# GNN layer 1: ScalarE takes every second unit's normalisation; softmax with fewer and finer steps

## The chip, the cores and the metric

One Trainium2 chip, one of its cores. The kernel is one launch on that core. The metric is the device time of an execution in microseconds; the kernel before has a median of 4487.82 us in three runs (4478.18 to 4491.72). Engines: TensorE is PE, VectorE is DVE, ScalarE is ACT, GpSimd is POOL, SyncE is SP (it only issues transfers here).

## The reference, cut to what matters

Two graph networks over 50000 nodes and 50000 edges, edges sorted by destination, features of 128.

```python
h = jnp.maximum(_layernorm(x), 0.0)
x = x + L0_gnn(h, src, dst, ...)      # three layers: agg = segment_sum(h[src], dst); agg = (agg + h) * inv
                                      # h = relu(_layernorm(agg @ W + b, g, be)); the third without norm and relu
h = jnp.maximum(_layernorm(x), 0.0)
x = x + L1_gnn(h, ...)                # two transformer_conv with rel_t_enc = cos(rel_t * Wt + bt) in the edge features
# transformer_conv, four heads:
alpha = einsum('ehc,ehc->eh', q[dst], k[src] + e) / sqrt(C)
expa = exp(alpha - segment_max(alpha, dst)[dst])
attn = expa / (segment_sum(expa, dst)[dst] + 1e-16)
out = segment_sum(attn * (v[src] + e), dst) + x @ Wskip + bskip
```

## The kernel before, in words

Edges lie in 128 partitions of 392 (EC) consecutive edges each. A **unit** is seven columns of that layout (J = 7), so 896 edges; NU = 56 units make a pass. `build` (line 2467) runs eleven stages with a barrier between them: index, first, sage 1, sage 2, resid, score 0, softmax, weighted, score 1, softmax, scatter.

`sage_phase` (line 868) is one GNN layer. Per unit u, POOL gathers seven columns of rows by index into R (L921; eight slots, GB). DVE adds them up along the edge order (`scan`, L1016) and forms X = R * lastf + L (L1029). ACT squares X into SQ (L1126); DVE sums the squares (L1079) and forms the variance ve (L1082); ACT takes the square root sd (L1140); DVE the reciprocal rs (L1090). Then X is multiplied by rs per row, `normalise`. In layer 1 (`embed` is true) DVE does this with one instruction for the unit (L1094), in layer 2 ACT does it with seven, one per column, with the column of rs as a scale (L1147). PE transposes X into psA (L1242), ACT drains it as hT with relu (L1155), PE multiplies by the weights (L1255), ACT drains O (L1164), SP stores it.

Layer 1 also makes the edge features. DVE computes angles (L1057 to L1061), ACT takes the sine into EA (`encode`, L1181, in another table than the square root, so every two units the table changes once each way), PE transposes EA (L1267), ACT drains eaT (L1189), PE multiplies by st.we (L1279), ACT drains E in four pieces (L1198, pairs 0 to 3), SP stores both halves of E (L962). E has XB = 4 slots.

The order on each engine is written out by hand, one iteration k for each unit (lines 1097 ff. for DVE, 1204 ff. for ACT, 1270 ff. for PE). ACT in iteration k of layer 1: hT of unit k-4, eaT, O of k-5, E pieces 0 and 1, squares of k, then for odd k square root of k-1 and sine of k-1, for even k the two the other way round, then E pieces 2 and 3. PE in iteration k: transposes of X of k-3, the first half of the edge products of k-4, the node products of k-4, the second half, transposes of EA of k-3. The semaphore nm counts normalised units, and PE's transposes wait for it. The chain hT, transposes, eaT, edge products, E goes back and forth between ACT and PE.

`score_phase` (line 1716) gathers H (L1753), and DVE, ACT and PE compute the scores alpha. DVE starts with `fill` (L1803), which waits for q_end.

`softmax_phase` (line 2350) has no loop over units: alpha is 128 x 4 heads x 392, all on DVE but one exponential (L2445, ACT) and two small products (PE). It builds masks, scans forward and backward for the segment's maximum, exchanges edge values over partitions, corrects, subtracts, takes the exponential, scans sums forward, zeroes all but segment ends, scans backward, exchanges, corrects, adds 1e-16, and multiplies by the reciprocal. Every step waits for the one before (`Chain.link`).

Of the kernel before, what the change touches and what calls it, by code (L numbers as in the profile page):

```python
# [10 lines left out]
ALU = mybir.AluOpType  # L11
ACT = mybir.ActivationFunctionType
AX = mybir.AxisListType

P = 128
# [6 lines left out]
BIG = 1.0e38  # L22
# [17 lines left out]
class Chain:  # L40
# [12 lines left out]
    def link(self, ins):  # L53
        self.mark(ins)
        self.wait()
# [812 lines left out]
def sage_phase(nc, st, layer, table, self_e, out_t):  # L868
# [3 lines left out]
    embed = layer == 1  # L872
    width = W0COLS if embed else P
    slots = 1 if embed else 2
    LB, OB, NB, AHEAD, EB, XB, VB = 4, 4, 4, 3, 4, 4, 4
    names = (["fence", "step", "own", "xe", "sq", "ve", "sd", "rs", "nm", "tp", "ht", "y", "o", "tail", "rel", "ang", "tenc", "etp",
              "ea", "ey", "eo", "o2", "tx"]
             + [f"rs{k}" for k in range(GB)] + [f"{n}{k}" for n in ("ld", "st", "sx", "lv") for k in range(4)] + [f"{n}{k}" for n, c in (("ms", EB), ("es", XB)) for k in range(c)])
    s = fresh_semaphores(nc, st, names + [f"fix_{n}" for n in ["c", "fence", "step", "sd", "ve", "nm", "tp", "ht", "y", "o", "tx"]])
# [8 lines left out]
    with ExitStack() as ctx:  # L888
# [19 lines left out]
        wide = lambda ap: ap.rearrange("p (j d) -> p j d", d=P)  # L908
        per_row = lambda ap: ap.unsqueeze(2).broadcast_to([P, J, P])
        affine = 0 if layer == 1 else 2  # L910

        @block.gpsimd
        def _(pool):
# [79 lines left out]
        def _(dve):  # L993
# [91 lines left out]

            def inverse(u):
                dve.wait_ge(s["sd"], u + 1)
                if not embed and u >= 2:
                    dve.wait_ge(s["nm"], u - 1)
                nc.vector.reciprocal(rs[:, u % 2, :], sd[:, u % 2, :]).then_inc(s["rs"], 1)  # L1090
                dve.wait_ge(s["rs"], u + 1)

# [4 lines left out]
            for k in range(NU + 6):  # L1097
                if not embed and 2 <= k < NU + 2:
                    inverse(k - 2)
                if k < NU:  # L1100
                    sums(k)
                if not embed and k >= 6:
                    with_x(k - 6)
                if 1 <= k <= NU:
                    variance(k - 1)
                    own.wait()
                if embed and 2 <= k < NU + 2:
                    inverse(k - 2)
                if 1 <= k <= NU:
                    variance_of_mean(k - 1)  # L1110
                if embed and 2 <= k < NU + 2:
                    normalise(k - 2)
                    dve.wait_ge(s["nm"], k - 1)
                if embed and k < NU:
                    angles(k)
            nc.vector.tensor_copy(st.tail[:, :], R[:, (NU - 1) % GB, J - 1, 0:P]).then_inc(s["tail"], 1)
# [4 lines left out]
        def _(act):  # L1121
# [20 lines left out]
            def normalise(u):  # L1142
                act.wait_ge(s["rs"], u + 1)
                act.wait_ge(s["sq"], u + 1)
                for j in range(J):
                    x = X[:, u % NB, j * P:(j + 1) * P]
                    ins = act.activation(x, x, ACT.Copy, scale=rs[:, u % 2, j:j + 1])  # L1147
                ins.then_inc(s["nm"], 1)

            def features(u):  # L1150
                for h, (lo, n) in enumerate(HALVES):
# [52 lines left out]
            for k in range(NU + 5):  # L1204
                if 4 <= k < NU + 4:
                    features(k - 4)
                    if embed:
                        edge_features(k - 4)
                if k >= 5:
                    products_out(k - 5)  # L1210
                    if not embed:
                        scaled_products_out(k - 5)
                if embed and 4 <= k < NU + 4:
                    edge_products_out(k - 4, (0, 1))
                if not embed and 2 <= k < NU + 2:
                    normalise(k - 2)
                if k < NU:
                    squares(k)
                if not embed and k + 1 < NU:
                    own_rows(k + 1)  # L1220
                if 1 <= k <= NU:
                    if not embed:
                        deviation(k - 1)
                    elif k % 2:
                        deviation(k - 1)
                        encode(k - 1)
                    else:
                        encode(k - 1)
                        deviation(k - 1)
                if embed and 4 <= k < NU + 4:  # L1230
                    edge_products_out(k - 4, (2, 3))
# [2 lines left out]
        @block.tensor  # L1234
        def _(pe):
            def transposes(u):
                pe.wait_ge(s["nm"], u + 1)
                for h, (lo, n) in enumerate(HALVES):
                    if u >= 1:
                        pe.wait_ge(s["ht"], 2 * (u - 1) + h + 1)  # L1240
                    for j in range(n):
                        ins = nc.tensor.transpose(psA[:, h, j * P:(j + 1) * P],  # L1242
                                                  X[:, u % NB, (lo + j) * P:(lo + j + 1) * P], st.ident[:, :])
                    ins.then_inc(s["tp"], 1)
# [471 lines left out]
def score_phase(nc, st, conv, table, qe):  # L1716
# [12 lines left out]
    with ExitStack() as ctx:  # L1729
# [55 lines left out]
        def _(dve):  # L1785
# [42 lines left out]
            def scores(v):  # L1828
# [7 lines left out]
                    st.alpha[:, :, u * J:(u + 1) * J].rearrange("p h t -> p t h"),  # L1836
                    dots[:, v % 2, :].rearrange("p (t h) -> p t h", h=HEADS), scale, None, ALU.mult))

            for k in range(NU + 1):
                cols = fill(k) if k < NU else iter(())  # L1840
                next(cols, None)
# [508 lines left out]
def softmax_phase(nc, st):  # L2350
# [4 lines left out]
    with ExitStack() as ctx:  # L2355
# [5 lines left out]
        top = sb("top", [P, 2, H])  # L2361
        both = sb("both", [P, 2, 2 * H])
        part = sb("part", [P, 2 * H])
        pen_in = sb("pen_in", [P, 2, EC])
        out_of = sb("out_of", [P, 2, EC])
        first_only, ends_here = sb("first_only", [P, EC]), sb("ends_here", [P, EC])
        block = ctx.enter_context(nc.Block())
        inside = (st.in_first, st.in_last)

        @block.vector  # L2370
        def _(dve):
            own = Chain(dve, s["step"])
            link = own.link

            for side in range(2):
                link(nc.vector.tensor_scalar(pen_in[:, side, :], inside[side][:, :], BIG, -BIG,
                                             ALU.mult, ALU.add))
                link(nc.vector.tensor_scalar(out_of[:, side, :], inside[side][:, :], -1.0, 1.0,
                                             ALU.mult, ALU.add))

            link(nc.vector.tensor_tensor(first_only[:, :], st.in_first[:, :], out_of[:, 1, :], ALU.mult))
            link(nc.vector.tensor_tensor(out_of[:, 0, :], out_of[:, 0, :], out_of[:, 1, :], ALU.mult))
            link(nc.vector.tensor_scalar(ends_here[:, :], st.contn[:, :], -1.0, 1.0, ALU.mult, ALU.add))
            only_in = (first_only[:, :], st.in_last[:, :])

            for h in range(H):
                link(nc.vector.tensor_tensor_scan(fwd[:, h, :], st.pen[:, :], st.alpha[:, h, :], -BIG,
# [18 lines left out]
                                             ALU.max))  # L2406
            for h in range(H):
                for side in range(2):
                    link(nc.vector.scalar_tensor_tensor(seg[:, h, :], pen_in[:, side, :], top[:, side, h:h + 1],
                                                        seg[:, h, :], ALU.add, ALU.max))  # L2410
            link(nc.vector.tensor_tensor(st.alpha[:, :, :], st.alpha[:, :, :], seg[:, :, :], ALU.subtract))
            nc.vector.memset(part[:, :], 0.0).then_inc(s["x"], 1)
            dve.wait_ge(s["x"], 1)
            dve.wait_ge(s["e"], 1)
            for h in range(H):
                link(nc.vector.tensor_tensor_scan(fwd[:, h, :], st.cont[:, :], st.alpha[:, h, :], 0.0,
                                                  ALU.mult, ALU.add))

            link(nc.vector.tensor_tensor(fwd[:, :, :], fwd[:, :, :],
                                         ends_here[:, :].unsqueeze(1).broadcast_to([P, H, EC]), ALU.mult))  # L2420
            for h in range(H):
                link(nc.vector.tensor_tensor_scan(seg[:, h, ::-1], st.contn[:, ::-1], fwd[:, h, ::-1], 0.0,
                                                  ALU.mult, ALU.add))
            link(nc.vector.tensor_scalar(part[:, 0:H], seg[:, :, 0], 1.0, None, ALU.mult))

            link(nc.vector.tensor_scalar(part[:, H:2 * H], seg[:, :, EC - 1], st.two_ended[:, 0:1], None,
# [1 line left out]
            nc.vector.memset(both[:, :, :], 0.0).then_inc(s["t"], 1)  # L2428
            dve.wait_ge(s["t"], 1)
            dve.wait_ge(s["u"], 1)  # L2430
            link(nc.vector.tensor_copy(top[:, :, :].rearrange("p s h -> p (s h)"), st.psB[:, 0, 0:2 * H]))
            link(nc.vector.tensor_tensor(seg[:, :, :], seg[:, :, :],
                                         out_of[:, 0, :].unsqueeze(1).broadcast_to([P, H, EC]), ALU.mult))
            for h in range(H):
                for side in range(2):
                    link(nc.vector.scalar_tensor_tensor(seg[:, h, :], only_in[side], top[:, side, h:h + 1],
                                                        seg[:, h, :], ALU.mult, ALU.add))
            link(nc.vector.tensor_scalar(seg[:, :, :], seg[:, :, :], 1e-16, None, ALU.add))
            link(nc.vector.reciprocal(fwd[:, :, :], seg[:, :, :]))
            link(nc.vector.tensor_tensor(st.alpha[:, :, :], st.alpha[:, :, :], fwd[:, :, :], ALU.mult))  # L2440

        @block.scalar
        def _(act):
            act.wait_ge(s["x"], 1)
            act.activation(st.alpha[:, :, :], st.alpha[:, :, :], ACT.Exp).then_inc(s["e"], 1)  # L2445

        @block.tensor
        def _(pe):
# [18 lines left out]
def build(nc, a, out):  # L2467
# [23 lines left out]
    with ExitStack() as ctx:  # L2491
# [4 lines left out]
        st.dstf, st.ew, st.rel, st.lastf = (sb(n, [P, EC]) for n in ("dstf", "ew", "rel", "lastf"))  # L2496
        st.cont, st.contn, st.pen, st.penn = (sb(n, [P, EC]) for n in ("cont", "contn", "pen", "penn"))
        st.in_first, st.in_last = sb("in_first", [P, EC]), sb("in_last", [P, EC])
        st.inv_e, st.eps_e, st.last_inv = sb("inv_e", [P, EC]), sb("eps_e", [P, EC]), sb("last_inv", [P, EC])
        st.aux = sb("aux", [P, EC, W0COLS - P])  # L2500
        st.alpha = sb("alpha", [P, HEADS, EC])
# [70 lines left out]
```

## Time and profile before

| | |
|---|---|
| median of three runs | 4487.82 us (4478.18 to 4491.72) |
| the profiled execution | 4496.66 us, its span 4494.8 us |
| busy in the span | PE 69%, DVE 75%, ACT 49%, POOL 61% |
| mean granted clock of PE | 0.802 |
| layer 1 (sage 1), first gather to the first of layer 2 | 773.0 to 1352.2 us; gathers 773.0 to 1289.3 |
| layer 2, gathers | 1352.2 to 1865.7 us |
| score 0, gathers of H | 2484.3 to 2975.6 us |
| first softmax, the last instruction on DVE starts | 3063.74 us; first load of the stage behind it 3066.35 us |
| second softmax, from its first instruction to its last on DVE | 3882.77 to 3946.01 us |

All times from the trace are microseconds from the start of the span. A duration is that of one instruction; instructions of one engine that don't wait for each other overlap a little, so the distance between two starts is what an instruction costs its engine.

### The profile page before, as it was taken

To read this page: it belongs to the slowest core of one execution; us is meant where nothing else is said; L and a number is where in the kernel's file an instruction comes from. 1 tells how busy PE (TensorE), PEld (TensorE's weight loads), DVE (VectorE), ACT (ScalarE), POOL (GpSimd) and SP (SyncE) were. 2 spreads that over 40 slices of the span, in tenths; PEclk is the share of its full clock that TensorE was granted. 3 is DMA by queue.
4 is the path that set the end of the run, shared out by engine and by line. 5 is a ranking of instruction groups with operands and counts; after the bars stand their busy time and mean duration, and the time that the engine had idled before them with its cause. 6 is when DMAs were issued, how large, how long until landed. Compare 5 with 4: busy or idle time off the path is not lost. (4 is left out here: it accounts for less than half of the span.)

```text
span 4494.8 us, 54167 instructions
## 1 busy us (share of the span) xinstructions
PE 3088.4 (69%) x13816; PEld 2035.7 (45%) x13816; DVE 3391.8 (75%) x8722; ACT 2224.8 (49%) x5811; POOL 2762.2 (61%) x2813
## 2 busy tenths in 40 slices
PE   7257776688873666648878688755767887466663
PEld 2145555466662444424444344434554444244441
DVE  9878886899966777668786577779976777775552
ACT  8257776688875888847776011102431111044441
POOL 0077775777747777477775777730017777257776
PEclk9689998899995666667888778877987788688886
DMA  5067776899976889769998566637985666287772
GB/s 153 25 203 253 252 257 215 248 326 323 332 250 216 299 297 302 263 233 358 358 351 306 179 206 209 210 116 266 374 309 183 212 205 212 83 302 255 254 254 83
DMA packets 523629, 1093.75 MB, mean 243 GB/s; under 512 B 144144, under 2 KB 248408, under 8 KB 522735
## 3 DMA queue, kind: packets, MB, share of 16 engines
q1 hardware_dynamic: 432406, 906.28, 59.2%
q0 software_dynamic: 90912, 184.01, 13.5%
q8 instruction: 112, 1.84, 0.2%
q14 instruction: 199, 1.62, 0.1%
HBM read 544.99 MB, written 583.13 MB: 251 GB/s over the span
## 5 line engine op out<-in xcount | busy, mean ns | idle before, releaser
L1884 PE MATMUL psB<-w,hsT 128*128 128x256 f32 x1568 | 565.3, 487 | 0.0
L1859 ACT ACTIVATE hsT<-psA 128x512 f32<-128x512 f32 x224 | 113.5, 542 | 906.7 <-PE psA L1870 897.6
L2112 POOL DMA_INDIRECT out<-C,node_i x392 | 387.5, 989 | 230.1 <-DVE C L2181 116.1
L921 POOL DMA_INDIRECT R<-t,src_i x392 | 398.2, 1016 | 148.1 <-issue 147.8
L683 POOL DMA_INDIRECT R<-in_x,xidx_i x392 | 394.0, 1005 | 141.4 <-issue 141.4
L921 POOL DMA_INDIRECT R<-t,gl_i x392 | 395.3, 1008 | 126.6 <-issue 126.3
L1430 POOL DMA_INDIRECT R<-t,gl_i x392 | 389.0, 992 | 126.7 <-issue 126.7
L1753 POOL DMA_INDIRECT H<-hx,gl_i x392 | 373.1, 952 | 119.5 <-issue 119.5
L1753 POOL DMA_INDIRECT H<-c,gl_i x392 | 372.9, 951 | 119.5 <-issue 119.2
L1884 PEld LDWEIGHTS psB<-w,hsT 128*128 128x128 f32 x1568 | 319.7, 230 | 145.4 <-issue 83.7
L1016 DVE SCALAR_TENSOR_TENSOR R<-R,cont 128x128 f32<-128x128 f32 x782 | 274.6, 351 | 100.0 <-DMA R<-t,gl_i 74.8
L1821 DVE TENSOR_TENSOR psB<-psB,E 128x256 f32<-128x256 f32 x448 | 176.6, 394 | 186.5 <-PE psB L1884 186.3
L1255 PE MATMUL psB<-w,hT 128*128 128x128 f32 x1568 | 310.3, 354 | 0.0
L1870 PE MATMUL psA<-ident,H 128*128 128x128 f32 x784 | 137.3, 328 | 220.8 <-DMA H<-hx,gl_i 113.3
L1255 PEld LDWEIGHTS psB<-w,hT 128*128 128x128 f32 x1568 | 257.6, 247 | 59.8 <-issue 57.8
L1627 PE MATMUL psB<-w,hT 128*128 128x256 f32 x784 | 284.4, 490 | 0.0
L1242 PE MATMUL psA<-ident,X 128*128 128x128 f32 x784 | 146.4, 342 | 191.2 <-ACT hT L1155 107.1
L856 PE MATMUL psB<-w,hT 128*128 128x128 f32 x1568 | 241.6, 296 | 0.0
L1803 DVE COPY_PREDICATED Q<-goes_on_i,Q 128x128 f32<-128x128 int32 x782 | 235.0, 301 | 8.6 <-issue 0.5
L1926 POOL DMA_INDIRECT cap<-R,cap_i x14 | 13.9, 994 | 356.8 <-DVE C L2008 356.8
L1870 PEld LDWEIGHTS psA<-ident,H 128*128 128x128 f32 x784 | 111.5, 170 | 255.1 <-DMA H<-hx,gl_i 127.3
L843 PE MATMUL psA<-ident,X 128*128 128x128 f32 x784 | 113.5, 287 | 162.2 <-DVE X L760 162.1
(419 smaller groups left out, 8250.6 us busy)
## 6 DMA issues: line engine op xcount, KB each, us to landing
sums<-R SPq DMA_DIRECT2D x224, 448.0 KB, 4.8
t<-O SPq DMA_DIRECT2D x112, 448.0 KB, 4.5
edge_emb<-E SPq DMA_DIRECT2D x112, 448.0 KB, 4.8
E<-edge_emb SPq DMA_DIRECT2D x112, 448.0 KB, 5.1
vj<-V SPq DMA_DIRECT2D x112, 448.0 KB
V<-vj SPq DMA_DIRECT2D x112, 448.0 KB, 6.8
t<-O SPq DMA_DIRECT2D x56, 462.0 KB, 2.8
xe<-R SPq DMA_DIRECT2D x56, 448.0 KB, 4.2
```

The source lines that it names most:

```text
L683: nc.gpsimd.indirect_dma_start(R[:, u % ring, j, :], None, x[:, :], bass.IndirectOffsetOnAxis(st.xidx_i[:, t:t + 1], 0)).then_inc(rows_in[ ...
L856: ins = nc.tensor.matmul(bank[:, j * P:(j + 1) * P], hT[:, i % 2, (lo + j) * P:(lo + j + 1) * P], st.w[0][:, :], start=False, stop=(j == n ...
L921: nc.gpsimd.indirect_dma_start(R[:, u % GB, j, :], None, table[:, :], bass.IndirectOffsetOnAxis(index[:, t:t + 1], 0)).then_inc(rows_in[u ...
L1016: own.mark(nc.vector.scalar_tensor_tensor(row, before, st.cont[:, t:t + 1], row, ALU.mult, ALU.add))
L1255: ins = nc.tensor.matmul(bank[:, j * P:(j + 1) * P], hT[:, u % 2, (lo + j) * P:(lo + j + 1) * P], st.w[layer][:, :], start=False, stop=(j ...
L1430: nc.gpsimd.indirect_dma_start(R[:, u % GB, j, :], None, st.t2[:, :], bass.IndirectOffsetOnAxis(st.gl_i[:, t:t + 1], 0)).then_inc(rows_in[ ...
L1627: ins = nc.tensor.matmul(bank[:, j * 2 * P:(j + 1) * 2 * P], hT[:, u % 2, (lo + j) * P:(lo + j + 1) * P], st.w4[:, 0, 2 * P:4 * P], start= ...
L1753: nc.gpsimd.indirect_dma_start(H[:, v % KB, j, :], None, table[:, :], bass.IndirectOffsetOnAxis(st.gl_i[:, t:t + 1], 0)).then_inc(rows_in[ ...
L1803: ins = nc.vector.copy_predicated(Q[:, v % QB, j, :], st.goes_on_i[:, t:t + 1].broadcast_to([P, P]), after)
L1870: ins = nc.tensor.transpose(psA[:, 2 * (v % 2) + h, j * P:(j + 1) * P], H[:, v % KB, lo + j, :], st.ident[:, :])
L1884: ins = nc.tensor.matmul(bank[:, j * 2 * P:(j + 1) * 2 * P], hsT[:, v % 2, (lo + j) * P:(lo + j + 1) * P], st.w4[:, conv, 0:2 * P], start= ...
L2112: nc.gpsimd.indirect_dma_start(out[:, :], bass.IndirectOffsetOnAxis(st.node_i[:, t:t + 1], 0), C[:, u % OB, j * P:(j + 1) * P], None, boun ...
```

## The change

In layer 1 DVE still normalises the units with even u; those with odd u are normalised by ACT by columns, as in layer 2, in iteration u + 2 between squares and square root. ACT signals on a semaphore of its own, na; `turns` counts an engine's units. In layer 2 ACT still does all units. The reciprocal of layer 2 now waits for one unit's multiplies more. E has three slots instead of four, which frees the space for masks that outlive a stage.

In softmax the masks are built once, at the start of the first score stage; subtraction and exponential go head by head; the backward scan takes the maximum over the running sums and so needs no mask of segment ends; 1e-16 is added in two other instructions.

```diff
-    LB, OB, NB, AHEAD, EB, XB, VB = 4, 4, 4, 3, 4, 4, 4
+    LB, OB, NB, AHEAD, EB, XB, VB = 4, 4, 4, 3, 4, 3, 4
+        def by_act(u):
+            return not embed or u % 2 == 1
+        def turns(u):
+            return u // 2 + 1 if embed else u + 1
...
             def inverse(u):
                 dve.wait_ge(s["sd"], u + 1)
-                if not embed and u >= 2:
-                    dve.wait_ge(s["nm"], u - 1)
+                if u >= 2 and by_act(u):
+                    dve.wait_ge(s["na"], turns(u) - 1)
...
-                if embed and 2 <= k < NU + 2:
+                if 2 <= k < NU + 2 and not by_act(k - 2):
                     normalise(k - 2)
-                    dve.wait_ge(s["nm"], k - 1)
+                    dve.wait_ge(s["nm"], turns(k - 2))
...
                 if k < NU:
                     squares(k)
+                if embed and 2 <= k < NU + 2 and by_act(k - 2):
+                    normalise(k - 2)
...
-                pe.wait_ge(s["nm"], u + 1)
+                pe.wait_ge(s["na" if by_act(u) else "nm"], turns(u))
...
+            def masks():
+                for side, inside in enumerate((st.in_first, st.in_last)):
+                    own.link(nc.vector.tensor_scalar(st.pen_in[:, side, :], inside[:, :], BIG, -BIG, ALU.mult, ALU.add))
+                own.link(nc.vector.tensor_scalar(st.in_neither[:, :], st.in_last[:, :], -1.0, 1.0, ALU.mult, ALU.add))
+                own.link(nc.vector.tensor_tensor(st.first_only[:, :], st.in_first[:, :], st.in_neither[:, :], ALU.mult))
+                own.link(nc.vector.tensor_tensor(st.in_neither[:, :], st.in_neither[:, :], st.first_only[:, :],
+                                                 ALU.subtract))
+            if conv == 0:
+                masks()
...
-            link(nc.vector.tensor_tensor(st.alpha[:, :, :], st.alpha[:, :, :], seg[:, :, :], ALU.subtract))
-            nc.vector.memset(part[:, :], 0.0).then_inc(s["x"], 1)
-            dve.wait_ge(s["x"], 1)
-            dve.wait_ge(s["e"], 1)
+                nc.vector.tensor_tensor(st.alpha[:, h, :], st.alpha[:, h, :], seg[:, h, :], ALU.subtract
+                                        ).then_inc(s["x"], 1)
+            dve.wait_ge(s["x"], H)
             for h in range(H):
+                dve.wait_ge(s["e"], h + 1)
                 link(nc.vector.tensor_tensor_scan(fwd[:, h, :], st.cont[:, :], st.alpha[:, h, :], 0.0,
                                                   ALU.mult, ALU.add))
-            link(nc.vector.tensor_tensor(fwd[:, :, :], fwd[:, :, :],
-                                         ends_here[:, :].unsqueeze(1).broadcast_to([P, H, EC]), ALU.mult))
-            for h in range(H):
                 link(nc.vector.tensor_tensor_scan(seg[:, h, ::-1], st.contn[:, ::-1], fwd[:, h, ::-1], 0.0,
-                                                  ALU.mult, ALU.add))
+                                                  ALU.mult, ALU.max))
...
-            link(nc.vector.tensor_copy(top[:, :, :].rearrange("p s h -> p (s h)"), st.psB[:, 0, 0:2 * H]))
-            link(nc.vector.tensor_tensor(seg[:, :, :], seg[:, :, :],
-                                         out_of[:, 0, :].unsqueeze(1).broadcast_to([P, H, EC]), ALU.mult))
+            link(nc.vector.tensor_scalar(top[:, :, :].rearrange("p s h -> p (s h)"), st.psB[:, 0, 0:2 * H], 1e-16, None,
+                                         ALU.add))
+            link(nc.vector.scalar_tensor_tensor(seg[:, :, :], seg[:, :, :], 1e-16,
+                                                st.in_neither[:, :].unsqueeze(1).broadcast_to([P, H, EC]),
+                                                ALU.add, ALU.mult))
...
-            link(nc.vector.tensor_scalar(seg[:, :, :], seg[:, :, :], 1e-16, None, ALU.add))
...
-            act.wait_ge(s["x"], 1)
-            act.activation(st.alpha[:, :, :], st.alpha[:, :, :], ACT.Exp).then_inc(s["e"], 1)
+            for h in range(H):
+                act.wait_ge(s["x"], h + 1)
+                act.activation(st.alpha[:, h, :], st.alpha[:, h, :], ACT.Exp).then_inc(s["e"], 1)
```

## Rows read from the trace of the kernel before

**Rows 1.** Stretches of layer 1: us, busy (instructions), PEclk, DMA share, GB/s

```profile
900.00:1200.00 300.00, 256.87 (x1424) 197.04 (x1424) 285.02 (x785) 254.96 (x456) 230.78 (x228) 0.96 1.02 327
1009.18:1018.36 9.18, 7.02 (x33) 5.12 (x32) 8.76 (x25) 7.35 (x15) 7.05 (x8) 0.81 1.01 334
```

**Rows 2.** Timeline of DVE, layer 1: start us, us, engine line op out<-in xcount

```profile
999.89 0.62 DVE L1057 TENSOR_TENSOR ang<-rel,wt 128x448 f32<-128x448 f32 x1
...
1007.95 1.08 DVE L1094 TENSOR_TENSOR X<-X,rs 128x896 f32<-128x896 f32 x1
1009.07 0.62 DVE L1057 TENSOR_TENSOR ang<-rel,wt 128x448 f32<-128x448 f32 x1
```

**Rows 3.** Who waited for whom, 900 to 1200 us: total us, times, longest

```profile
PE psA L1242 <- ACT hT L1155: 42.9, 33, 2.2
ACT E L1198 <- PE psB L1279: 18.3, 41, 1.1
ACT SQ L1126 <- DVE X L1029: 15.6, 21, 1.1
...
ACT sd L1140 <- DVE ve L1082: 7.3, 16, 0.5
```

**Rows 4.** Timeline of ACT, layer 1

```profile
1001.03 1.34 ACT L1155 ACTIVATE hT<-psA,gb 128x512 f32<-128x512 f32 x2
...
1005.01 0.60 ACT L1198 ACTIVATE E<-psB 128x512 f32<-128x512 f32 x1 [0.21 <-PE psB L1279]
...
1008.06 0.21 ACT L1140 ACTIVATE sd<-ve 128x7 f32<-128x7 f32 x1 [0.48 <-DVE ve L1082]
...
1010.80 1.35 ACT L1155 ACTIVATE hT<-psA,gb 128x512 f32<-128x512 f32 x2
...
1016.28 0.60 ACT L1198 ACTIVATE E<-psB 128x512 f32<-128x512 f32 x1 [0.76 <-PE psB L1279]
1016.77 0.94 ACT L1126 ACTIVATE SQ<-X 128x896 f32<-128x896 f32 x1
1017.61 0.57 ACT L1181 ACTIVATE EA<-ang 128x448 f32<-128x448 f32 x1
```

**Rows 5.** Timeline of ACT, layer 2: the multiplies by columns

```profile
1604.73 2.17 ACT L1147 ACTIVATE X<-X,rs 128x128 f32<-128x128 f32 x7
```

**Rows 6.** Timeline of ACT, tail of layer 1

```profile
1314.10 1.35 ACT L1155 ACTIVATE hT<-psA,gb 128x512 f32<-128x512 f32 x2
...
1322.30 1.35 ACT L1155 ACTIVATE hT<-psA,gb 128x512 f32<-128x512 f32 x2
```

**Rows 7.** Transfers of tile E, 990 to 1030 us

```profile
DMA to landing us min/median/max: 4.2/5.0/6.0
```

**Rows 8.** Timeline of DVE, second softmax

```profile
3882.77 0.36 DVE L2376 TENSOR_SCALAR pen_in<-in_first 128x392 f32<-128x392 f32 x1 [2.52 <-PEq L2532]
...
3885.97 0.97 DVE L2387 TENSOR_TENSOR_SCAN fwd<-pen,alpha 128x392 f32<-128x392 f32 x1
...
3906.31 5.26 DVE L2409 SCALAR_TENSOR_TENSOR seg<-pen_in,top,seg 128x392 f32<-128x392 f32 x8
...
3915.18 4.00 DVE L2416 TENSOR_TENSOR_SCAN fwd<-cont,alpha 128x392 f32<-128x392 f32 x4 [1.65 <-ACT alpha L2445]
3919.21 1.79 DVE L2419 TENSOR_TENSOR fwd<-fwd,ends_here 128x1568 f32<-128x1568 f32 x1
...
3935.01 0.98 DVE L2438 TENSOR_SCALAR seg<-seg 128x1568 f32<-128x1568 f32 x1
```

**Rows 9.** Timeline of DVE, start of the first score stage

```profile
2488.99 0.30 DVE L1803 COPY_PREDICATED Q<-goes_on_i,q_end 128x128 f32<-128x128 int32 x1 [20.55 <-DMA q_end<-q1e,end_i]
```

**Rows 10.** Line 1753, gathers of the first score stage: ns min/median/max, first and last start

```profile
L1753 POOL DMA_INDIRECT H<-hx,gl_i x392: 940/944/1066, 2484.3 to 2975.6; - x196
```

**Rows 11.** Timelines of DVE and POOL, layer 2

```profile
1495.52 1.09 DVE L1043 TENSOR_TENSOR X<-R,lastf 128x896 f32<-128x896 f32 x1
...
1496.03 1.40 POOL L921 DMA_INDIRECT R<-t,gl_i  x1 [0.30 <-issue]
```

More of the change, by code:

```diff
@@ L874, in sage_phase @@
     slots = 1 if embed else 2
-    LB, OB, NB, AHEAD, EB, XB, VB = 4, 4, 4, 3, 4, 4, 4
-    names = (["fence", "step", "own", "xe", "sq", "ve", "sd", "rs", "nm", "tp", "ht", "y", "o", "tail", "rel", "ang", "tenc", "etp",
+    LB, OB, NB, AHEAD, EB, XB, VB = 4, 4, 4, 3, 4, 3, 4
+    names = (["fence", "step", "own", "xe", "sq", "ve", "sd", "rs", "nm", "na", "tp", "ht", "y", "o", "tail", "rel", "ang", "tenc", "etp",
               "ea", "ey", "eo", "o2", "tx"]
@@ L1147, in normalise @@
                     ins = act.activation(x, x, ACT.Copy, scale=rs[:, u % 2, j:j + 1])
-                ins.then_inc(s["nm"], 1)
+                ins.then_inc(s["na"], 1)
             def features(u):
@@ L2363, in softmax_phase @@
         part = sb("part", [P, 2 * H])
-        pen_in = sb("pen_in", [P, 2, EC])
-        out_of = sb("out_of", [P, 2, EC])
-        first_only, ends_here = sb("first_only", [P, EC]), sb("ends_here", [P, EC])
         block = ctx.enter_context(nc.Block())
-        inside = (st.in_first, st.in_last)
         @block.vector
@@ L2373, in _ @@
             link = own.link
-            for side in range(2):
-                link(nc.vector.tensor_scalar(pen_in[:, side, :], inside[side][:, :], BIG, -BIG,
-                                             ALU.mult, ALU.add))
[L2378 to L2384, printed above, removed]
+            only_in = (st.first_only[:, :], st.in_last[:, :])
             for h in range(H):
@@ L2408, in _ @@
                 for side in range(2):
-                    link(nc.vector.scalar_tensor_tensor(seg[:, h, :], pen_in[:, side, :], top[:, side, h:h + 1],
+                    link(nc.vector.scalar_tensor_tensor(seg[:, h, :], st.pen_in[:, side, :], top[:, side, h:h + 1],
                                                         seg[:, h, :], ALU.add, ALU.max))
-            link(nc.vector.tensor_tensor(st.alpha[:, :, :], st.alpha[:, :, :], seg[:, :, :], ALU.subtract))
-            nc.vector.memset(part[:, :], 0.0).then_inc(s["x"], 1)
-            dve.wait_ge(s["x"], 1)
-            dve.wait_ge(s["e"], 1)
+                nc.vector.tensor_tensor(st.alpha[:, h, :], st.alpha[:, h, :], seg[:, h, :], ALU.subtract
+                                        ).then_inc(s["x"], 1)
+            dve.wait_ge(s["x"], H)
             for h in range(H):
+                dve.wait_ge(s["e"], h + 1)
                 link(nc.vector.tensor_tensor_scan(fwd[:, h, :], st.cont[:, :], st.alpha[:, h, :], 0.0,
                                                   ALU.mult, ALU.add))
-            link(nc.vector.tensor_tensor(fwd[:, :, :], fwd[:, :, :],
-                                         ends_here[:, :].unsqueeze(1).broadcast_to([P, H, EC]), ALU.mult))
-            for h in range(H):
                 link(nc.vector.tensor_tensor_scan(seg[:, h, ::-1], st.contn[:, ::-1], fwd[:, h, ::-1], 0.0,
-                                                  ALU.mult, ALU.add))
+                                                  ALU.mult, ALU.max))
             link(nc.vector.tensor_scalar(part[:, 0:H], seg[:, :, 0], 1.0, None, ALU.mult))
@@ L2498, in build @@
         st.in_first, st.in_last = sb("in_first", [P, EC]), sb("in_last", [P, EC])
+        st.pen_in, st.first_only, st.in_neither = (
+            sb("pen_in", [P, 2, EC]), sb("first_only", [P, EC]), sb("in_neither", [P, EC]))
         st.inv_e, st.eps_e, st.last_inv = sb("inv_e", [P, EC]), sb("eps_e", [P, EC]), sb("last_inv", [P, EC])
```

## The prediction

> **What bounds the kernel now.** The busy table and the stretches by stage (table ahead) came first. No engine is busy throughout, so each part of the change is judged in its own stage: GNN layer 1 from 773 to 1352 us, and the two softmax stages, where only the vector engine (DVE) works for most of the time. Differences within 0.3% (13.5 us) are about what a measurement of this kernel can't tell from no change.
>
> Then layer 1 in its steady part, 900 to 1200 us. [rows 1] is the granted clock of TensorE (PE) there, [rows 2] is DVE's timeline. DVE runs without a gap: the angle multiply L1057 starts at 999.89 and again at 1009.07, so one unit takes 9.18 us, and 56 units are the layer. The multiply by rs, L1094, holds DVE from 1007.95 to 1009.07, 1.12 us. At first sight every second one removed would give 0.56 us per unit.
>
> Who would be late next? [rows 3] are the waits in the same stretch, 300/9.18 = 32.7 units. ScalarE (ACT) waits for DVE 15.6 + 7.3 = 22.9 us, 0.70 us per unit, and for PE 18.3 us, 0.56 per unit. So ACT has only 0.70 us per unit that a slower DVE leaves it; the rest is a chain that it forms with PE. [rows 4] is that chain on ACT's timeline. PE can transpose a unit only after hT (L1155) has drained the bank before, and ACT can drain E (L1198) only after PE has multiplied. PE is idle for 42.9 us in this stretch, up to 2.2 at a time, until such an hT comes [rows 3]. ACT is thus nearly as full as DVE although its busy share is lower.
>
> **The change, part by part.**
>
> (a) DVE in layer 1: 28 multiplies go, 28 x 1.12 = 31 us of DVE, or 8.06 us in an odd unit and 9.18 in an even one, 8.62 on average. This counts only down to the pace of whoever is next.
>
> (b) ACT in layer 1: 28 x 7 column multiplies come. Layer 2 has the same instruction: seven take 2.17 us, the last one's 0.43 overlapping the next [rows 5], so (2.17 - 0.43)/6 = 0.29 each and 2.04 us for a unit. They are put between squares (L1126) and the square root (L1140) of an odd iteration. Behind them on ACT's queue are the square root, the table load and sine for EA, two drains of E, and then the next unit's hT, for which PE waits. No other table is needed: layer 2's copies with a pointer scale load none.
>
> ACT's loop if it never waits for DVE, from [rows 4]: hT to the second E 1001.03 to 1005.01, 3.98; E to squares 1016.28 to 1016.77, 0.49; squares 0.85 (1016.77 to 1017.61); multiplies 2.04; square root to next hT 1008.06 to 1010.80, 2.74. An odd iteration is 10.10 us. An even one is bounded by the ACT and PE chain that the layer's tail shows with DVE finished: hT at 1314.10 and 1322.30, 8.20 [rows 6]. Together 18.30, or 9.15 per unit, already the present 9.18.
>
> On top come the drops of PE's clock. From 1009.18 to 1018.36 the granted clock is 0.81 [rows 1]: 38% of the stretch, 3.5 us, at 1.2 in place of 2.4 GHz, after PE had sat idle for 2.2 us. The second E of that iteration starts at 1016.28, not at 1010.80 + 3.98 = 1014.78, so ACT loses 1.5 us. Now DVE's slack absorbs it; when ACT sets the pace, it is lost. Over 900 to 1200 the clock is 0.96, so 8% or 24 us at the low level, seven drops in 16.3 pairs: 0.64 us per pair. That makes 18.94, or 9.47 per unit. The other way, from the waits: a pair takes 18.36 now, less 1.40 of waits for DVE, plus 2.04, is 19.00, or 9.50, and somewhat less because instructions that don't wait overlap by 0.1 us. I take 9.45. Over the 50 units of the steady part: 50 x (9.45 - 9.18) = +13.5. Two hiccups of 1.3 us that DVE now takes from late gathers vanish under ACT's lag: -2.6. Layer 1: **+11 us**. Bounds: 9.15 minus a little below (no drops, -4), every pair with a drop above (18.30 + 1.5 = 19.80, 9.90, +33).
>
> The tail adds nothing: unit 55's multiplies fall in the iteration that starts at 1314.10, after which ACT has idle time while PE multiplies. In that iteration no squares, root or sine are left.
>
> (c) XB from 4 to 3: E's slot is reused a unit earlier. The store of E lands in 4.2 to 6.0 us [rows 7]; it is issued one iteration after the drain, and the slot is wanted again two iterations later, some 18 us. Nothing, covered by about 12 us; if SP were that late, the wait would be on ACT in front of E. SP's queue has no step that moves.
>
> (d) Layer 2: the reciprocal of unit u now waits for the multiplies of u-1, where it waited for those of u-2. It also waits for the square root of u, which ACT issues behind the multiplies of u-1. Nothing.
>
> (e) Softmax, twice, all on DVE's own chain, read in the second [rows 8]. The seven mask instructions go: 3882.77 to 3885.97, 3.20 us. The subtraction of the maximum was one instruction, then a memset, then the exponential on ACT, until the scans start: from the end of L2409 at 3911.57 to 3915.18, 3.6. Now there are four subtractions among the other work and the exponentials run under them. Four pieces cost between 1.8 (no fixed cost, L2419 has the same shape as one) and 2.6 (0.66 each, the pace of L2409's pieces, 5.26 for eight), I take 2.1: -1.5. The multiply by ends_here, 1.79 + 0.04: -1.83, because the backward scan takes a maximum, of the same length. The add of 1e-16, 0.98 + 0.03: -1.01, folded into the neighbours. One two-input multiply becomes one with a scalar, +0.05. Sum -7.5 per softmax, **-15 us** (-13.5 to -16). Nothing runs beside it that could become the bound.
>
> (f) The masks are now built once, at the start of the first score stage, five instructions of 0.4 to 0.6, 2.4 us. DVE waits there for 20.6 us, until q_end has landed at 2488.99 [rows 9]; hidden, or +2.4 without that cover.
>
> Sum: -15 + 11 = **-4 us**. The profiled execution took 4496.66 (span 4494.8 and 1.9 around it), 8.8 above the median of the three runs, 4487.82. Forecast 4492.7 against the first, 4484 against the second.
>
> **The rivals.**
>
> 1. *The gathers set the pace, layer 1 gets faster.* Seven gathers need 7 x (0.94 + 0.30) = 8.7 us, and the 392 of the score stage start within 491.3 us, 8.77 per unit [rows 10]. In layer 1 they are slowed: in layer 2 the gather that starts at 1496.03 takes 1.40, not 0.94, and ends 0.82 after DVE's two-input multiply L1043 ends at 1496.61 [rows 11]. Fewer such multiplies, fewer such delays. The Trainium skill (SBUF — State Buffer, on the port pair that VectorE and GpSimd share) says that a VectorE instruction with two SBUF inputs locks out a GpSimd one that reads SBUF, and that ScalarE takes part in no such lock; by that rule the trace agrees, and layer 1's gathers gain. If ACT's drops stay hidden too, the pace is about 9.05: 50 x -0.13 - 2.6 = -9, in all -24, 4464. Against it: ACT's loop above.
> 2. *Layer 1 doesn't move.* ACT's loop at 9.15 fits in DVE's old pace, and the transfers hold that pace: their engines' share is 1.02 over this stretch [rows 1]. Then -15 in all: 4473. Against it: the share is 1.02 at 327 GB/s and 1.01 at 334 GB/s [rows 1], so it doesn't say that nothing more goes in, and it does nothing for ACT's own loop.
> 3. *The clock drops in every pair.* The multiplies stretch PE's idle time before an even hT: PE is idle 2.2 us when two hT lie 9.77 apart (1001.03 to 1010.80 in [rows 4]), so 2.5 when they lie 10.10 apart. If each pair has its drop, 9.90 per unit: +36 - 2.6 = +33, in all +18, 4506, slower. It decides from 87% of the pairs (9.80 per unit); seven of 16 have it now.
> 4. *It does less than it says:* layer 1 as forecast, softmax's subtractions not hidden, masks in the open: -15 becomes -10, 4489. Small.
>
> **How the numbers follow.** Forecast 0.43 (its own range 4478 to 4491), rival 1 0.22, rival 2 0.17, rival 3 0.13, rival 4 0.05. Faster by over 0.3% means below 4474.3: rival 1, most of rival 2: 0.34. Slower, above 4501.3: most of rival 3, 0.12. Within: 0.54. The range takes in rival 1 and most of rival 3: 4462 to 4502.
>
> **What would show it.** In layer 1: DVE with gaps, ended by ACT's square root (L1140's result); ACT without waits on DVE's X; hT of ACT some 18.9 us apart per pair, 10.1 and more behind the odd one; about ten us more from the first gather to the end of the layer, and PE waiting longer for hT. Ten or more drops of the clock. In softmax: scans right behind the last subtraction, and 7.5 us less from the last score to the first load of the stage behind. Wrong would be: ACT still waiting for DVE's X in layer 1 (then 1 or 2), or the mean clock there far below 0.96 (then 3).

## The result and the profile after

The changed kernel took 4492.2 us in the median of 20 runs, the kernel before 4485.0 in 20 runs beside them. The ratio is 1.002, 95% interval 1.0012 to 1.0028: about 7 us more (5 to 13 by the interval), inside what was called no change, where 4 us less were forecast. The profiled execution has a span of 4495.6 us. The busy table of the changed kernel with one group of the page, the gathers of layer 1, and then the stretches view for 900 to 1200 us (us, then busy time and count of PE, PEld, DVE, ACT, POOL, then PEclk, DMA share, GB/s):

```profile
PE 3098.6 (69%) x13816; PEld 2041.9 (45%) x13816; DVE 3356.1 (75%) x8685; ACT 2278.7 (51%) x6013; POOL 2769.7 (62%) x2813
L928 POOL DMA_INDIRECT R<-t,src_i x392 | 411.2, 1049 | 148.1 <-issue 148.1
```

```profile
900.00:1200.00 300.00, 251.56 (x1367) 191.56 (x1368) 259.75 (x735) 272.90 (x543) 232.63 (x222) 0.94 0.99 311
```

The last line answers to [rows 1]: 222 instructions of POOL, all of them gathers, a granted clock of 0.94 for 0.96 and 311 GB/s. Where layer 1 starts and ends shows in the first and last starts of its gathers and of layer 2's (view of the line L928; count, shortest, median and longest in ns, then the starts):

```profile
L928 POOL DMA_INDIRECT R<-t,src_i x392: 940/947/2325, 771.3 to 1300.8; - x196
L928 POOL DMA_INDIRECT R<-t,gl_i x392: 940/944/1826, 1372.7 to 1887.0; - x196
```

From the first start of each: layer 1 takes 1372.7 - 771.3 = 601.4 us. In the kernel before the same two gathers start at 773.0 and 1352.2: 579.2. So layer 1 lost **22.2 us**. Softmax is measured as the prediction asked, from the last score on DVE to the first load of the stage behind. The second softmax, before and then after:

```profile
3880.05 0.20 DVE L1835 TENSOR_SCALAR alpha<-dots 128x28 f32<-128x28 f32 x1
3948.62 0.32 SPq L2129 DMA_DIRECT2D V<-vj  x1
```

```profile
3888.99 0.20 DVE L1844 TENSOR_SCALAR alpha<-dots 128x28 f32<-128x28 f32 x1
3949.58 0.32 SPq L2149 DMA_DIRECT2D V<-vj  x1
```

That is 68.57 us before and 60.59 after, 7.98 less; the first softmax went from 68.77 to 60.58, 8.19 less. Together softmax gives back **16.2 us**. From the stage's first instruction on DVE on it is 7.6 us in the first and 7.4 in the second. The other 0.6 us each time lie ahead of that instruction, for which DVE now waits 1.95 us in place of 2.5. 22.2 - 16.2 = 6.0, where the medians differ by 7.2. The two profiled spans differ by only 0.8 us: the stages outside layer 1 and softmax vary by a few us between executions of the same code. From the first gather of layer 2 to the first of the score, for one, they took 1124.6 to 1133.3 us in the thirteen traces.

What layer 1 waits for now (engine, buffer and line <- releaser: us, count, longest), over 900 to 1200 us:

```profile
PE psA L1251 <- ACT hT L1162: 49.0, 32, 2.5
ACT E L1205 <- PE psB L1288: 23.7, 46, 1.1
DVE gl_i L1006 <- DMA R<-t,src_i: 11.4, 10, 3.0
DVE rs L1097 <- ACT sd L1147: 8.1, 14, 1.0
DVE ang L1064 <- ACT EA L1188: 4.9, 10, 0.5
```

ACT's wait for DVE's X, 15.6 us in [rows 3], is gone. DVE now waits, for gathers and for ACT's square root and sine. ACT's timeline (start, duration, instruction, [idle before it <- what ended it]) shows the pace:

```profile
1034.65 1.35 ACT L1162 ACTIVATE hT<-psA,gb 128x512 f32<-128x512 f32 x2
1038.77 0.60 ACT L1205 ACTIVATE E<-psB 128x512 f32<-128x512 f32 x1 [1.04 <-PE psB L1288]
1040.23 0.60 ACT L1205 ACTIVATE E<-psB 128x512 f32<-128x512 f32 x1 [0.86 <-PE psB L1288]
1040.72 0.94 ACT L1133 ACTIVATE SQ<-X 128x896 f32<-128x896 f32 x1
1044.45 1.35 ACT L1162 ACTIVATE hT<-psA,gb 128x512 f32<-128x512 f32 x2
1048.43 0.60 ACT L1205 ACTIVATE E<-psB 128x512 f32<-128x512 f32 x1 [0.21 <-PE psB L1288]
1048.92 0.94 ACT L1133 ACTIVATE SQ<-X 128x896 f32<-128x896 f32 x1
1049.76 2.14 ACT L1154 ACTIVATE X<-X,rs 128x128 f32<-128x128 f32 x7
1051.81 0.19 ACT L1147 ACTIVATE sd<-ve 128x7 f32<-128x7 f32 x1
1054.54 1.35 ACT L1162 ACTIVATE hT<-psA,gb 128x512 f32<-128x512 f32 x2
```

The odd iteration, with the seven multiplies of L1154, lasts 1054.54 - 1044.45 = 10.09 us, the even one ahead of it 9.80. Where the clock does not fall the even one takes 8.20. PE's timeline says which:

```profile
1035.58 1.03 PE L1251 MATMUL psA<-ident,X 128*128 128x128 f32 x7 [2.48 <-ACT hT L1162]
1036.63 3.57 PE L1288 MATMUL psB<-we,eaT 128*128 128x256 f32 x8
1045.37 1.02 PE L1251 MATMUL psA<-ident,X 128*128 128x128 f32 x7 [0.58 <-ACT hT L1162]
1046.43 1.97 PE L1288 MATMUL psB<-we,eaT 128*128 128x256 f32 x8
```

After an idle time of 2.48 us the eight products L1288 take 3.57 us, one iteration later 1.97. The granted clock is 0.83 between the first two hT and 1.00 between the next two: in the first stretch it is at 1.2 GHz for 3.4 us, and the second E comes 5.58 us behind its hT in place of 3.98, 1.6 later. That happened in two of three pairs of units, and in a steady rhythm, two pairs with a fall and one without, from 862 to 1289 us. That makes 16 falls of 3.4 us (54 us at the low level), where the kernel before had 10 (34 us). The stage's first 70 and last 50 us, which are not steady, are left out of both counts.

The softmax, second time, DVE; the lines answer to [rows 8]:

```profile
3911.65 1.29 DVE L2416 SCALAR_TENSOR_TENSOR seg<-pen_in,top,seg 128x392 f32<-128x392 f32 x2
3912.97 0.57 DVE L2418 TENSOR_TENSOR alpha<-alpha,seg 128x392 f32<-128x392 f32 x1
3918.37 0.57 DVE L2418 TENSOR_TENSOR alpha<-alpha,seg 128x392 f32<-128x392 f32 x1
3918.97 0.97 DVE L2423 TENSOR_TENSOR_SCAN fwd<-cont,alpha 128x392 f32<-128x392 f32 x1
```

The last subtraction ends at 3918.94 and the first scan starts at 3918.97. The exponentials run on ACT in four pieces, three under DVE's work ahead of it and the last under that scan:

```profile
3918.97 0.53 ACT L2450 ACTIVATE alpha<-alpha 128x392 f32<-128x392 f32 x1 [1.27 <-DVE alpha L2418]
```

### The profile page after: what moved, and what is told of

Same layout as the page of the kernel before. It is cut to its first block and busy times, and to the rows that moved or that the text cites. A ratio compares the mean times of both kernels' runs of the same rounds, so it can differ in the third digit from the quotient of the medians.

```text
span 4495.6 us, 54340 instructions
## 1 busy us (share of the span) xinstructions
PE 3098.6 (69%) x13816; PEld 2041.9 (45%) x13816; DVE 3356.1 (75%) x8685; ACT 2278.7 (51%) x6013; POOL 2769.7 (62%) x2813
## 5 line engine op out<-in xcount | busy, mean ns | idle before, releaser
L928 POOL DMA_INDIRECT R<-t,src_i x392 | 411.2, 1049 | 148.1 <-issue 148.1
L928 POOL DMA_INDIRECT R<-t,gl_i x392 | 396.1, 1011 | 126.6 <-issue 126.6
```

What stands on the lines that cost most here:

```text
L928: nc.gpsimd.indirect_dma_start(R[:, u % GB, j, :], None, table[:, :], bass.IndirectOffsetOnAxis(index[:, t:t + 1], 0)).then_inc(rows_in[u ...
```

## The experiments

Each was timed beside the kernel before, five to twelve executions of it unless said otherwise; the interval is the 95% interval of the ratio. The pace of layer 1 is the mean distance between the hT of neighbouring units over 45 units of the one profiled execution; its length and the falls are counted as above. The kernel before: 9.19 us, 579.2 us, 10 falls; changed: 9.66, 601.4, 16.

| run | ratio to before (95%) | pace, us | layer 1, us | falls |
|---|---|---|---|---|
| e1_softmax_only | 0.9973 (0.9958 to 0.9988) | 9.21 | 578.5 | 11 |
| e2_act_only | 1.0053 (1.0033 to 1.0073) | 9.66 | 602.9 | 16 |
| e3_fill_gap | 0.9995 (0.9981 to 1.0009) | 9.29 | 585.6 | 2 |
| e7_fill_old_order | 0.9965 (0.9951 to 0.9979) | 9.21 | 578.1 | 1 |
| e9_fill_less | one execution, 4506.7 us, beside 4485.6 before | 9.69 | 603.4 | 17 |
| e4_quarter | 0.9957 (0.9942 to 0.9971) | 9.27 | 580.5 | 10 |
| e6_all_act | 1.0084 (1.0065 to 1.0103) | 10.24 | 631.4 | 7 |
| e5_halves | 0.9948 (0.9927 to 0.9969) | 8.96 | 565.9 | 1 |
| e8_two_columns | 0.9953 (0.9937 to 0.9969) | 9.38 | 584.4 | 5 |
| e10_changed_again | 1.0013 (1.0004 to 1.0022) | 9.65 | 600.9 | 16 |
| e11_halves_again | 0.9944 (0.993 to 0.9957) | 9.08 | 570.8 | 2 |

**The two halves of the change, alone.** In the first the changed kernel gives layer 1 back to DVE, with three slots of E; in the second only layer 1 is changed, with four slots.

```diff
 e1:  def by_act(u):
-        return not embed or u % 2 == 1
+        return not embed
      def turns(u):
-        return u // 2 + 1 if embed else u + 1
+        return u + 1
 e2:  before.py with the change's lines in sage_phase, but XB = 4
```

> The change without its part in layer 1: DVE normalises all units there again; E keeps three slots, softmax is the new one. My theory (ScalarE's loop in layer 1 costs 22 us, softmax gives 15): layer 1, from its first gather to layer 2's, takes 579 us as before, the run is 15 us shorter than the kernel before (ratio 0.9967), and the mean pace of hT is 9.19 us. Rival (three slots of E, or the later waits, cost the time in layer 1): layer 1 stays near 590 to 601 us and the run is about equal to the kernel before or slower.

> The kernel before with the layer 1 part alone, and four slots for E. My theory: layer 1 takes 601 us as in the changed kernel, the run is 22 us longer than before (ratio 1.005). Rival (three slots of E are to blame): layer 1 near 579 to 590 us, ratio 1.000 to 1.002.

The softmax alone gained 0.27% (12 us of 4500, the interval 5 to 19), layer 1 alone lost 0.53% (24 us, 15 to 33). Their sum is +12 us; the change measured 7 (5 to 13), so within the intervals nothing is left over. Layer 1 of e2 is that of the changed kernel with four slots, and of e1 that of before with three: XB costs nothing that shows (602.9 beside 601.4 us, 578.5 beside 579.2).

**Is it the clock?** PE's idle time ahead of an even hT is filled with transposes of the identity into columns of a bank that nobody reads then. The signal y of the node products moves behind them; ACT drains that O only in its next iteration, and its distances between hT without a fall stay 10.09 and 8.20 us.

```diff
+        FILL = 14
...
-                    ins.then_inc(s["y"], 1)
+                    if not (embed and u % 2 and h):
+                        ins.then_inc(s["y"], 1)
...
+                if embed and k % 2 and k >= 5:
+                    for _ in range(FILL):
+                        ins = nc.tensor.transpose(psB[:, 1, 3 * P:4 * P], st.ident[:, :], st.ident[:, :])
+                    ins.then_inc(s["y"], 1)
```

e7 is the same with FILL = 10 on top of e1, where DVE sets the pace; e9 has FILL = 4 in the changed kernel.

> The changed kernel with 14 transposes of the identity more on TensorE after each odd iteration of layer 1, into columns that nobody reads; they fill 1.9 of the 2.5 us in which it waits for hT. My theory (half of the loss is TensorE's clock, which falls in two of three pairs): the clock stays at 1.0 in layer 1, each pair takes 18.3 us instead of 19.35, hT comes every 9.15 to 9.2 us, layer 1 takes about 576 to 580 us, the run is 15 us below the kernel before. Rival A (the clock is a symptom, ScalarE or the gathers are late anyway): the pace stays near 9.6 and layer 1 near 600 us. Rival B (the gathers and DVE hold a higher floor): 9.3 to 9.4, layer 1 585 to 590 us.

> As the softmax part alone (DVE normalises all units), with ten idle-filling transposes on TensorE after each odd iteration, so that its clock doesn't fall in layer 1 either. My theory: there DVE sets the pace at 9.18 and covers ScalarE's loss by the clock, so nothing changes: pace 9.18 to 9.22, layer 1 578 us, ratio to the kernel before 0.997. Rival (the falls of the clock cost time in the kernel before as well): pace 9.0, layer 1 570 us, ratio 0.995.

> As the run with the filled gap, with four transposes instead of fourteen, so that TensorE is idle 2.0 us behind an odd iteration instead of 2.5 (changed kernel) and about 0.9 (fourteen). My theory: ScalarE's pair stays 18.3 us plus 1.6 for each fall of the clock; with less idle time the clock falls in fewer pairs than the two of three of the changed kernel, about one of three: pace 9.4, layer 1 590 us. If the length of the idle time above 1 us made no difference: 9.65 and 601 us as in the changed kernel. If any filling sufficed: 9.2 to 9.3, 580 to 586 us.

PE's timeline, waits and stretch of e3:

```profile
1044.35 1.69 PE L1308 MATMUL psB<-ident 128*128 128x128 f32 x14
1046.99 1.02 PE L1252 MATMUL psA<-ident,X 128*128 128x128 f32 x7 [0.95 <-ACT hT L1163]
1048.04 1.97 PE L1290 MATMUL psB<-we,eaT 128*128 128x256 f32 x8
```

```profile
PE psA L1252 <- ACT hT L1163: 28.6, 33, 2.5
DVE gl_i L1007 <- DMA R<-t,src_i: 23.6, 16, 3.3
```

```profile
900.00:1200.00 300.00, 271.24 (x1639) 214.93 (x1639) 263.56 (x756) 283.02 (x564) 231.42 (x226) 0.99 1.01 322
```

With 0.95 us of idle time left the products take 1.97 us in the even iteration too, the clock is 0.99, and layer 1 is 601.4 - 585.6 = 15.8 us shorter. So about 16 of the 22 us are the falls, by the traces. 14 falls fewer at 1.6 us each would be 22; what kept it at 16 comes below. The times agree, less sharply: the ratio went from 1.0020 to 0.9995, 11 us. The profiled execution of e3 was its fastest, 4479.9 us beside a median of 4496.5.

The expectation was still missed: 576 to 580 us and 15 us below the kernel before were its theory, 585.6 us and 2 us below came, the numbers of its rival B (a floor held by the gathers and DVE). The trace bears the rival out. POOL and ACT in e3:

```profile
POOL R L929 <- issue: 68.9, 226, 0.3
```

```profile
1059.92 0.95 ACT L1134 ACTIVATE SQ<-X 128x896 f32<-128x896 f32 x1 [1.01 <-DVE X L1037]
```

No pause of POOL between two gathers of layer 1 was longer than 0.32 us, here or in any other run. So its 226 gathers in 300 us came without a hold-up by the others: 300/226 x 7 = 9.29 us per unit, and 9.29 is the pace of e3. ACT's loop, 18.29 us per pair or 9.15 per unit, catches up with the gathers and is held up again and again: three odd iterations took 11.61, 11.10 and 11.40 us, the first with the wait shown, after DVE had waited 2.69 us for a gather; two of the three are followed by the two falls that are left. This is read from the trace; no run changed the gathers alone. In the changed kernel the gathers make 222 in 300 us, 9.46 per unit, still quicker than ACT's 9.66, and no distance between two hT in the steady part is above 10.10 us. e9 shows the same cover: DVE waited 27.8 us for gathers there, more than in e3, and no distance of hT is above 10.10 either.

In e7 the falls go too and layer 1 stays (578.1 and 578.5 us). Its stretch, and ACT's wait for DVE:

```profile
900.00:1200.00 300.00, 264.35 (x1596) 208.83 (x1596) 285.72 (x778) 256.39 (x456) 230.74 (x228) 1.00 1.03 326
```

```profile
ACT SQ L1134 <- DVE X L1037: 25.2, 33, 1.1
```

The same falls cost nothing where ACT has slack, as the prediction had it. e9 was to show whether fewer falls come when the idle time ends up at 2.0 us, shorter than in the kernel before. They did not get fewer:

```profile
1049.72 0.60 PE L1308 MATMUL psB<-ident 128*128 128x128 f32 x4
1052.37 1.02 PE L1252 MATMUL psA<-ident,X 128*128 128x128 f32 x7 [2.04 <-ACT hT L1163]
```

17 falls with 2.0 us of idle time at a pace of 9.69, 10 with up to 2.2 us at 9.19 in the kernel before. The theory (9.4 and 590 us) was wrong, and the length of the idle time alone does not say how often the clock falls. Its one execution stands for the count of falls and the pace; no ratio is drawn from it.

**How much of it by ACT.** Every fourth unit, and all.

```diff
 e4:
-            return not embed or u % 2 == 1
+            return not embed or u % 4 == 1
 (turns counts them; inverse(u) waits for na of unit u - 2 if ACT had it)
 e6:
-            return not embed or u % 2 == 1
+            return True
```

> The changed kernel, but in layer 1 ScalarE normalises only every fourth unit (u % 4 == 1), the other three are DVE's. My theory: ScalarE's loop over four units is 10.09 + 3 x 8.2 = 34.7 us plus about one fall of the clock, 1.6, so 9.07 per unit; DVE needs 8.90. Pace 9.0 to 9.1, layer 1 568 to 575 us, ratio to the kernel before 0.994 to 0.996. Rival (a unit on ScalarE costs its 2 us wherever slack there is): pace 9.4, ratio near 0.999. Rival (nothing gained below DVE's old pace): 9.2, ratio 0.997.

> The changed kernel with all units of layer 1 normalised by ScalarE, the suspected cost doubled. My theory: every iteration is 10.09 us on ScalarE, DVE has 8.06; TensorE is idle 2.5 us each time; with two falls of the clock in three iterations 10.09 + 1.07 = 11.15, with one in three 10.6. Layer 1 650 to 680 us, ratio 1.012 to 1.019. If the clock plays no part: 10.1 per unit, layer 1 625 us, ratio 1.007. Rival (gathers or DVE were what set 9.67 in the changed kernel): below 10, ratio under 1.003.

ACT in e6:

```profile
1120.91 1.35 ACT L1162 ACTIVATE hT<-psA,gb 128x512 f32<-128x512 f32 x2
1131.00 1.35 ACT L1162 ACTIVATE hT<-psA,gb 128x512 f32<-128x512 f32 x2
```

10.09 us for every unit, but about 11.2 in one of seven or eight, those with a fall. The sum of the ACT loop stands for every unit; the falls were expected in one to two of three iterations and came much more rarely, so the ratio, 1.0084, lies between the case without the clock (1.007) and the theory (1.012 to 1.019). PE is idle for about 2.5 us in each of these iterations: again not the idle time alone. With a quarter of the units the ratio is as expected (0.9957), but the pace, 9.27 for 9.0 to 9.1, and the length, 580.5 for 568 to 575 us, are not. POOL made 228 gathers in the 300 us, 9.21 per unit, and DVE waited 12.1 us for them, so the floor of e3 is the likely cause; no run tried it.

**The same work in equal portions.** Instead of every second unit whole, ACT takes columns 4 to 6 of every unit (e5; e8 takes 5 and 6): six column multiplies per pair for the seven of the change. DVE's instruction gets shorter for it. The reciprocal of unit u waits for ACT's columns of unit u - 2, and in e8 PE waits for both engines ahead of the second half.

```diff
+        DC = 4
...
             def normalise(u):          # DVE
-                nc.vector.tensor_tensor(wide(X[:, u % NB, :]), wide(X[:, u % NB, :]), per_row(rs[:, u % 2, :]),
+                x = wide(X[:, u % NB, :])[:, 0:DC, :]
+                nc.vector.tensor_tensor(x, x, rs[:, u % 2, 0:DC].unsqueeze(2).broadcast_to([P, DC, P]),
...
             def normalise(u):          # ACT
-                for j in range(J):
+                for j in range(DC if embed else 0, J):
...
-                pe.wait_ge(s["na" if by_act(u) else "nm"], turns(u))
                 for h, (lo, n) in enumerate(HALVES):
+                    pe.wait_ge(s["nm" if embed and h == 0 else "na"], u + 1)
```

> The changed kernel, but in layer 1 ScalarE normalises columns 4 to 6 of every unit and DVE columns 0 to 3 of every unit, so ScalarE has nearly the same work, 6 columns per pair instead of 7, but spread evenly. My theory: ScalarE's iteration is 8.05 + 0.88 = 8.9 us, TensorE's idle time 1.3 us each time and its clock doesn't fall; DVE needs 9.18 - 1.12 + 0.66 = 8.7; the pace is 8.9 to 9.1, layer 1 565 to 575 us, the run 20 to 28 us below the kernel before (ratio 0.994 to 0.9955). Rival (gathers and transfers hold 9.18 whatever the engines do): pace 9.2, layer 1 579 us, ratio 0.9967. Rival (work on ScalarE costs by its amount, not by where it stands): pace 9.5, ratio 1.001.

> As the halves run, but ScalarE takes columns 5 and 6 of each unit and DVE columns 0 to 4. In the halves run the pace was 8.96 with ScalarE never waiting for DVE's X, so ScalarE's 8.93 set it. My theory: ScalarE needs 8.05 + 0.58 = 8.63, DVE 9.18 - 1.12 + 0.79 = 8.85, seven gathers 8.8 and their delays: pace 8.88 to 8.95, layer 1 562 to 566 us, ratio 0.994 to 0.995, hardly apart from the halves run. Rival (ScalarE's work was not what set 8.96, the gathers are): pace 8.96 or more, same ratio.

> The changed kernel once more, unaltered, on the same chip as the halves: ratio to the kernel before 1.002 as first measured, layer 1 601 us. If the chip matters, it lies anywhere from 0.999 to 1.005.

> The halves kernel once more, beside the changed kernel on one chip: ratio to the kernel before 0.995, so 0.7% below the changed kernel; layer 1 566 to 572 us, hT every 8.95 us.

e10 is the changed kernel, on the same chip as e11, which is e5 again. e5, e10 and e11 came out as expected, but for the mean pace of e11, 9.08 for 8.95. ACT of e11, and PE:

```profile
1059.40 1.34 ACT L1164 ACTIVATE hT<-psA,gb 128x512 f32<-128x512 f32 x2
1064.71 0.97 ACT L1156 ACTIVATE X<-X,rs 128x128 f32<-128x128 f32 x3
1068.32 1.34 ACT L1164 ACTIVATE hT<-psA,gb 128x512 f32<-128x512 f32 x2
1073.63 0.97 ACT L1156 ACTIVATE X<-X,rs 128x128 f32<-128x128 f32 x3
1077.24 1.35 ACT L1164 ACTIVATE hT<-psA,gb 128x512 f32<-128x512 f32 x2
```

```profile
1069.24 1.08 PE L1253 MATMUL psA<-ident,X 128*128 128x128 f32 x7 [1.31 <-ACT hT L1164]
```

Nearly every unit takes 8.92 us, PE's idle time is 1.31, and the clock fell once (e5) and twice (e11) in the steady part of the layer, each time in an iteration that had come late, after 1.64, 4.14 and 2.35 us of idle time. That is 0.5% faster than the kernel before, in two sets of runs, and on one chip the medians of the two are 4494.0 (changed) and 4460.0 (halves). Of this 0.5%, softmax alone is 0.27%. In e11 three long distances (11.75, 11.04 and 10.25 us), each beside a wait of DVE for a gather, made the mean pace 9.08. With two columns (e8) the pace is 8.97 where nothing disturbs it, ACT waiting for DVE's reciprocal there. The pace and length, 9.38 and 584.4 us, missed the expectation of 8.88 to 8.95 and 562 to 566, in an execution with 11 gathers of over 1.9 us, while its ratio is that of e5 within the intervals.

## Why the prediction was right and wrong

The time fell inside the range and inside "no change", but on the other side of zero: layer 1 lost twice what was forecast, and that outweighed softmax. Step by step:

- **(a), (b), the loops: right.** The odd iteration is 10.09 us (10.10 by the sum), the undisturbed even one 8.20 (8.20), all-ACT 10.09 throughout. ACT no longer waits for DVE's X, and DVE waits for ACT's square root.
- **(b), the term for the clock: this step failed.** It carried over how often the clock fell before, 7 in 16.3 pairs, and so 0.64 us per pair. The change itself altered that: two of three pairs, 1.6 us each, 1.07 per pair. 18.29 + 1.07 = 19.36, or 9.68 per unit, against 9.66 measured and 9.45 taken. 50 x 0.21 = 10.5 us is nearly the whole miss in layer 1, +22.2 in place of +11. e3 showed that the falls cost this time by taking them away. The step had seen the longer idle time, 2.5 in place of 2.2 us, but left it to rival 3. The "two hiccups" of the same step did vanish under ACT's lag. Its lower bound, 9.15 without falls, leaves out the gathers, whose own rate in e3 is the pace of 9.29.
- **(c), (d): right.** Three slots cost nothing that shows (e1, e2). From layer 2 to the first gather of the score it took 2.5 us less, which is inside the spread given above: no loss.
- **(e): right.** 8.2 and 8.0 us per softmax for 7.5 forecast: 7.6 and 7.4 inside the stage, in the place forecast, and 0.6 each at its start that the sum did not have. e1 gives the 12 us (5 to 19) in the time. **(f): right**, the masks run under DVE's wait for q_end, [rows 9]. The score stage's start after:

```profile
2501.75 0.57 DVE L1854 TENSOR_TENSOR in_neither<-in_neither,first_only 128x392 f32<-128x392 f32 x1
2507.12 0.30 DVE L1812 COPY_PREDICATED Q<-goes_on_i,q_end 128x128 f32<-128x128 int32 x1 [4.81 <-DMA q_end<-q1e,end_i]
```

  The last mask ends 4.8 us before q_end lands.
- **Rival 1 fell.** The gathers did not get shorter: their mean went from 1016 to 1049 ns, although 28 two-input multiplies of DVE went, and ACT held the pace. The rival had one thing right: POOL never pauses, so the gathers are a floor close by (e3). By the rule of the Trainium skill (SBUF — State Buffer, on the port pair that VectorE and GpSimd share) the single delayed gather of [rows 11] is as it should be; that fewer such multiplies would speed up this layer does not follow from it, and the runs do not show it. Why the mean rose is open; with three columns of each unit given to ACT it was 983 and 993 ns.
- **Rival 2 fell** (layer 1 601.4 us, and 602.9 in e2). **Rival 3** had the right mechanism, and was too high: two of three pairs, not all. **Rival 4** did not happen: the exponentials and the masks are hidden.

What stays open is what decides in how many pairs the clock falls. Idle times of 2.2 us at 18.4 us per pair gave seven of 16, 2.0 or 2.5 us at 19.3 two of three, 2.5 us every 10.09 us one of seven or eight. Open too is whether DVE or the gathers hold the pace of the kernel before: DVE has no gap at 9.18, and POOL's 228 gathers in 300 us make 9.21.

## What to carry to other kernels

A loss that slack hides must be priced anew when the change uses up that slack: here both its price (0 to 1.6 us per fall) and its frequency changed, and the second was carried over from the old profile. Work moved to an engine that is part of a loop with another costs by where it stands: seven column multiplies in every second iteration lost 22 us of layer 1, six per pair in equal portions won 8 to 13. The traces of the second show neither a long iteration nor a long idle time of PE. Sum the odd and the even iteration of both engines before choosing "every second unit". And when one limit is lifted, look how far the next one is: here 6 of the 22 us were left, at the pace of gathers that never paused.

## What the runs showed of the hardware

The granted clock of TensorE fell to 1.2 GHz after idle times of 2.0 to 2.5 us, nearly always for 3.4 us, in some iterations and not in others with the same idle time; the shortest idle time ahead of a fall was 1.64 us (e5), and with 1.31 us in every iteration (e5, e11) there was none. In the changed kernel and its repeats it did so in a fixed rhythm, two pairs with a fall and one without. Fillers of 0.60 us left the falls (17), those of 1.69 us took nearly all away (2). Gathers started one behind the other with pauses of at most 0.32 us in every run, and yet their rate differed between kernels (222 to 235 in 300 us) by their own duration, 983 to 1055 ns in the mean. Some of them took over 1.9 us, against 0.94 for most: none of 392 in e7, 4 in the kernel before, 11 in e8, with no cause that the profile names.
